# A CIN recommender tower on one core: batch rows gathered as 64, seven times 128 and 64, into two slots

## The chip, the core and the metric

The kernel runs on one core of a Trainium2 chip. The metric is the device time of one execution in microseconds (us), lower is better. Every engine of the core (TensorE, or PE, with its weight loads as a row of their own, PEld; VectorE, or DVE; ScalarE, or ACT; GpSimd, or POOL; SyncE, or SP, which here only issues transfers) runs its own list of instructions in order and waits for the others on semaphores.

## The reference, cut to what matters

1024 rows of a batch each carry 39 ids, one for each of 39 tables with 16 numbers per entry. The gathered fields go through three layers that multiply every field with every feature of the layer below (the sums over the 16 numbers are kept), and the sums, together with 16 dense inputs, through a small top network.

```python
e = jnp.stack([tbl_0[ids[:, 0]], ..., tbl_38[ids[:, 38]]], axis=1)      # 1024 x 39 x 16
def _cin_layer(X0, Xi, W, b):
    Wr = W.reshape(H, F0_, Fi)
    return jnp.einsum('hjk,bjd,bkd->bhd', Wr, X0, Xi) + b[None, :, None]
X0 = embedded_features; Xi = X0
for W, b in Ws:                            # three layers, 128 features each
    Xi = _cin_layer(X0, Xi, W, b)
    res.append(Xi.sum(axis=2))
h = jnp.concatenate([z, dense_ctx], axis=1)
h = jnp.maximum(h @ W_top1 + b_top1, 0.0)
h = jnp.maximum(h @ W_top2 + b_top2, 0.0)
y = h @ W_top3
```

## The kernel before, in words

**Tiles, chunks and parts.** 128 columns of a matmul are 8 batch rows times 16 numbers: that is a tile, and there are 128 tiles (0 to 127). Four tiles are a chunk (32 batch rows, 512 columns, 32 chunks, 0 to 31). Sixteen tiles, so four chunks, are a block of 128 batch rows (8 blocks, `BT`). Chunk q holds tiles 4q to 4q+3. The rows of the batch come from the tables in parts; in the kernel before a part is a block of 128 rows.

**From the ids to the operands.** SP loads the ids of a part (`load_ids`, L203). POOL issues one indirect transfer for each of the 39 fields (`gather`, L304): it fetches one table row of 64 bytes per batch row into `e_land`, one batch row per partition. SP writes `e_land` to a scratch tensor in HBM in three pieces of 13 fields, the first 20 fields a second time behind the last (`store_fields`, L208 and L212; five transfers, counted by `e_stored`). From there SP loads, chunk by chunk, `x0a` (L220; two slots) and seven times `x0s` (L225; one slot for each of the seven), with the fields shifted against each other. There is one set of `ids_sb` and of `e_land`, so the gathers of part b+1 wait until part b is in the scratch tensor.

**The chunk's way.** VectorE multiplies `x0a` with each `x0s` (`pair_products`, L677, seven a chunk), TensorE multiplies the products with the first layer's weights (L390), and at one place in a chunk it transposes `x0a` (L381) so that ScalarE can copy the fields as per-row scales (`e_sc`). The first layer's result is split into two float32r parts. For chunk q+1 all of this stands in the instruction lists between the work on the tiles of chunk q: the seven pair products of chunk q+1 are spread over chunk q, the first ahead of VectorE's work on tile 4q, and the transposes of chunk q+1 stand in TensorE's list behind the third bank of tile 4q.

**The second layer, tile by tile.** TensorE makes ten banks a tile (L410, L411 and L412 are the three products of a bank), and there are five banks of PSUM for them. Six of the ten are scaled and summed by VectorE (L708 to L713); four are scaled by ScalarE into `prods` (L580) and summed by POOL. POOL's work for a tile is `add_banks` (three additions of 128x512, L321, which wait for ScalarE), then its gathers, then `finish_tile` (L325, L328, L333, whose result `x2t` TensorE reads for the third layer two tiles later, L421). ScalarE waits with the `prods` of a tile until POOL has added those of the tile before. The third layer and the top network of a block run during the sixteen tiles after it (L435 to L463).

**Order of the gathers on POOL.** At the start 39 gathers of part 0, then, once the ids of part 1 are there and part 0 is stored, 15 of part 1; the other 24 of part 1 follow in threes in tiles 0 to 7. From then on part b is gathered in threes in thirteen tiles, from the eleventh tile of block b-2 (tiles 11, 27, ...) to the eighth of block b-1 (tiles 23, 39, ...), so the tiles 8 to 10 of each block have none:

```python
for n in range(TILES):
    i, u = divmod(n, TPB)
    if u == TPB - EARLY and i + 2 < BT:
        pool.wait_ge(ids_loaded, (i + 3) * 16)
        pool.wait_ge(e_stored, (i + 2) * STORES)
    add_banks(n)
    ...                                  # three gathers, where the tile has any
    finish_tile(n)
```

**Order on SP.** Part 0 is stored, then chunks 0 and 1 are loaded. After that SP goes through the chunks: at chunk q it loads chunk q+2, and at the third chunk of a block it first stores the next part and waits for it. Each load waits for the pair products that free its slot.

**Ahead of the first tile** TensorE transposes the weights of the three layers (L365) and works out a bias (L483).

Of the kernel before, what the change touches and what calls it, by code (L numbers as in the profile page):

```python
# [6 lines left out]
I32 = mybir.dt.int32  # L7
# [4 lines left out]
P = 128  # L12
B = 1024
F = 39
D = 16
H = 128
BT = B // P
# [3 lines left out]
CH = 4  # L21
TILES = B * D // P
CHUNKS = TILES // TPC
TPB = TPC * CH
CB = TPC * TB
# [6 lines left out]
ROW = B * D  # L32
# [24 lines left out]
TL_USES = 5  # L57

PART = 13
GATHERS = 3  # L60
EARLY = 5
EARLY_FIELDS = GATHERS * EARLY
STORES = 16 * 5


def fields(k):
# [7 lines left out]
def cin_tower(nc, dense_ctx, ids, tables, W_top1, b_top1, W_top2, b_top2, W_top3,  # L74
              W0, b0, W1, b1, W2, b2, out):
    x0_dram = nc.dram_tensor("x0_scratch", (F + WRAP, ROW), F32, kind="Internal").ap()
    ctx = ExitStack()
    with ctx:
        def sb(name, shape, dt=F32):
            return ctx.enter_context(nc.sbuf_tensor(name, shape, dt))  # L80
# [4 lines left out]
        def sem(name):  # L85
            return ctx.enter_context(nc.semaphore(name))

        ident = sb("ident", [P, P])
        mask = sb("mask", [P, TB])
        ids_sb = sb("ids_sb", [P, F], I32)  # L90
        e_land = sb("e_land", [P, F, D])
        e_sc = sb("e_sc", [P, 2, TPC, F])
        x0a = sb("x0a", [PR, 2, 512])
        x0s = sb("x0s", [P, T0, 512])
# [55 lines left out]
        bias_done = sem("bias_done")  # L150
        bias_mm = sem("bias_mm")
        setup_done = sem("setup_done")
        ids_loaded = sem("ids_loaded")
        gathered = [sem(f"gathered{n}") for n in range(3)]
        e_stored = sem("e_stored")
        a_loaded = [sem("a_loaded0"), sem("a_loaded1")]
        b_loaded = [sem(f"b_loaded{t}") for t in range(T0)]
# [21 lines left out]
        def wait(eng, s, value):  # L179
            if value > 0:  # L180
                eng.wait_ge(s, value)
# [12 lines left out]
        def parts(p):  # L194
            return p * PART, (p + 1) * PART

        @block.sync
        def _(sp):
            def load_ids(b):
                if b:  # L200
                    for p in range(3):
                        sp.wait_ge(gathered[p], b * 16 * PART)
                sp.dma_start(ids_sb[:, :], ids[b * P:(b + 1) * P, :]).then_inc(ids_loaded, 16)  # L203

            def store_fields(b, p):
                f0, f1 = parts(p)
                sp.wait_ge(gathered[p], (b + 1) * 16 * PART)
                sp.dma_start(bass.AP(tensor=x0_dram.tensor, offset=x0_dram.offset + f0 * ROW + b * P * D,  # L208
                                     ap=[[D, P], [ROW, f1 - f0], [1, D]]), e_land[:, f0:f1, :]).then_inc(e_stored, 16)
                f1 = min(f1, WRAP)  # L210
                if f0 < f1:
                    sp.dma_start(bass.AP(tensor=x0_dram.tensor, offset=x0_dram.offset + (F + f0) * ROW + b * P * D,  # L212
                                         ap=[[D, P], [ROW, f1 - f0], [1, D]]), e_land[:, f0:f1, :]).then_inc(e_stored, 16)

            def load_x0a(q):

                wait(sp, pairs_made, (q - 1) * T0)
                if q >= 2:
                    sp.wait_ge(gr_ready, esc_use(q - 2) + 1)
                sp.dma_start(x0a[:, q % 2, :], bass.AP(tensor=x0_dram.tensor, offset=x0_dram.offset + q * 512,  # L220
                                                       ap=[[ROW, F], [0, SPT], [1, 512]])).then_inc(a_loaded[q % 2], 16)

            def load_x0s(q, t):
                wait(sp, pairs_made, (q - 1) * T0 + t + 1)
                sp.dma_start(x0s[0:PR, t, :], bass.AP(tensor=x0_dram.tensor, offset=x0_dram.offset + SPT * t * ROW + q * 512,  # L225
                                                      ap=[[ROW, F], [ROW, SPT], [1, 512]])).then_inc(b_loaded[t], 16)

            def load_dense(k):

                wait(sp, tl_ready, tl_use(k - 1, 1) if k else 0)  # L230
                sp.dma_start(dn[:, :], dense_ctx[k * P:(k + 1) * P, :]).then_inc(dense_loaded, 16)

            def store_y(k):
                sp.wait_ge(tl_done, tl_use(k, TL_USES))
                sp.dma_start(out[k * P:(k + 1) * P, :].rearrange("b o -> o b"), y_sb[:, :]).then_inc(y_free, 16)

            load_ids(0)
            w0v = W0.rearrange("h (a k) -> h a k", k=F)
            w0xv = w0x[:, 0:FX * F].rearrange("p (a k) -> p a k", k=FX)
            sp.dma_start(w0xv[:, :, 0:F], w0v).then_inc(w0_loaded, 16)  # L240
            sp.dma_start(w0xv[:, :, F:FX], w0v[:, :, 0:FX - F]).then_inc(w0_loaded, 16)
            sp.dma_start(w0y[:, 0:F * F], W0).then_inc(w0_loaded, 16)
            sp.dma_start(w0y[:, F * F:FX * F], W0[:, 0:(FX - F) * F]).then_inc(w0_loaded, 16)
            sp.dma_start(w1raw[:, 0:F * H], W1).then_inc(w1_loaded, 16)
            with nc.allow_non_contiguous_dma(reason="biases and the last layer's weights, once"):
                sp.dma_start(b0c[:, :], b0.rearrange("(p o) -> p o", o=1)).then_inc(small_loaded, 16)
                sp.dma_start(b1rep[:, :], b1.rearrange("(o h) -> o h", o=1).to_broadcast([P, H])).then_inc(small_loaded, 16)
                sp.dma_start(b2c[:, :], b2.rearrange("(p o) -> p o", o=1)).then_inc(small_loaded, 16)
                sp.dma_start(bt1[:, :], b_top1.rearrange("(m p) -> p m", p=P)).then_inc(small_loaded, 16)
                sp.dma_start(bt2[:, :], b_top2.rearrange("(m p) -> p m", p=P)).then_inc(small_loaded, 16)  # L250
                sp.dma_start(wt3[:, :], W_top3.rearrange("(m p) o -> p (m o)", p=P)).then_inc(small_loaded, 16)
            sp.dma_start(wt1[:, :, :], W_top1[0:3 * H, :].rearrange("(k p) n -> p k n", p=P)).then_inc(small_loaded, 16)
            sp.dma_start(wt1d[:, :], W_top1[3 * H:3 * H + ND, :]).then_inc(small_loaded, 16)
            sp.dma_start(wt2[:, :, :], W_top2.rearrange("(k p) n -> p k n", p=P)).then_inc(small_loaded, 16)
            sp.dma_start(w2raw[:, 0:F * H], W2).then_inc(w2_loaded, 16)

            for p in range(3):
                store_fields(0, p)
            load_ids(1)

            sp.wait_ge(wtr, 2)
            sp.wait_ge(e_stored, STORES)
            load_x0a(0)
            for t in range(T0):
                load_x0s(0, t)
            load_x0a(1)
            for t in range(T0):
                load_x0s(1, t)

            for q in range(CHUNKS):  # L270
                i, c = divmod(q, CH)
                if c == 0:
                    load_dense(i)
                if c == 2 and i >= 1:
                    store_y(i - 1)
                if c == 2 and i + 1 < BT:
                    for p in range(3):
                        store_fields(i + 1, p)
                    if i + 2 < BT:
                        load_ids(i + 2)  # L280
                    sp.wait_ge(e_stored, (i + 2) * STORES)
                if q + 2 < CHUNKS:
                    load_x0a(q + 2)
                    for t in range(T0):
                        load_x0s(q + 2, t)
            store_y(BT - 1)
            sp.wait_ge(y_free, 16 * (BT + 1))

        @block.gpsimd
        def _(pool):  # L290
# [9 lines left out]
            pool.affine_select(out=mask[:, :], in_=mask[:, :], compare_op=ALU.is_ge, fill=0.0,  # L300
                               base=D - 1, pattern=[[D, TB]], channel_multiplier=-1).then_inc(consts_done, 1)

            def gather(f):
                pool.indirect_dma_start(out=e_land[:, f, :], out_offset=None, in_=tables[f],  # L304
                                        in_offset=bass.IndirectOffsetOnAxis(ap=ids_sb[:, f:f + 1], axis=0),
                                        ).then_inc(gathered[f // PART], 16)

            pool.wait_ge(ids_loaded, 16)
            for f in range(F):
                gather(f)  # L310
            pool.wait_ge(ids_loaded, 32)
            pool.wait_ge(e_stored, STORES)
            for f in range(EARLY_FIELDS):
                gather(f)

            def add_banks(n):
                for e in range(NA - 1):
# [16 lines left out]

            for n in range(TILES):
                i, u = divmod(n, TPB)
                if u == TPB - EARLY and i + 2 < BT:
                    pool.wait_ge(ids_loaded, (i + 3) * 16)
                    pool.wait_ge(e_stored, (i + 2) * STORES)
                add_banks(n)  # L340
                if u >= TPB - EARLY and i + 2 < BT:
                    for m in range(GATHERS):
                        gather((u - TPB + EARLY) * GATHERS + m)
                if i + 1 < BT:
                    for f in range(EARLY_FIELDS + u * GATHERS, min(EARLY_FIELDS + (u + 1) * GATHERS, F)):
                        gather(f)
                finish_tile(n)

        @block.tensor
# [403 lines left out]
```

## Time and profile before

| | |
|---|---|
| median of three runs | 1375.97 us (1375.07 to 1376.07) |
| the profiled execution | 1375.65 us, its span 1373.9 us |
| TensorE busy | 1313.0 us, 96% of the span |
| POOL busy | 1078.7 us, 79% |
| VectorE busy | 1022.7 us, 74% |
| ScalarE busy | 754.1 us, 55% |
| indirect transfers (L304) | 312, mean 977 ns on POOL |

The span runs from the first to the last instruction; some 1.8 us of the time lie around it. All times within the kernel are counted from the start of the span. A matmul's record overlaps the next one's, so the distance between starts is the pace. The share of an engine is a mean over stretches that differ: the first 73 us, in which the weights are made ready and the first rows fetched, the long middle, and the last block's tail. A gather's row on POOL is how long POOL is at it; the table rows that it fetches land later.

### The profile page before, as it was taken

Reading aid. Unit: us, or ns where it says so; the run is one execution under the profiler, and the core shown is the slowest. Engines: PE = TensorE matmul, PEld = TensorE weight load, DVE = VectorE, ACT = ScalarE, POOL = GpSimd, SP = SyncE. Lnnn points to the kernel's source line nnn. Section 1 sums busy time; section 2 is a strip of 40 time slices with the busy share of each in tenths; the row PEclk is TensorE's granted clock in tenths of the full one; section 3 lists DMA queues with packets and bytes.
Section 4 is the critical chain, followed back from the end, with each engine's and each line's share of the span. In section 5 each row is a group of like instructions: output and inputs, shape, how many; then the busy total and the mean of one; then the engine's idle time right before and its main releaser. Section 6 shows DMA issues by size and latency. Waiting matters only on the chain.

```text
span 1373.9 us, 21764 instructions
## 1 busy us (share of the span) xinstructions
PE 1313.0 (96%) x5941; PEld 1013.0 (74%) x5941; DVE 1022.7 (74%) x3266; ACT 754.1 (55%) x2593; POOL 1078.7 (79%) x1090
## 2 busy tenths in 40 slices
PE   2499999999999999999999999999999999999997
PEld 2367677877778777787778777787777877787786
DVE  2178798768887688768877688776887868876881
ACT  2155565456655466546655556555665556655672
POOL 7678888887888878888788878888788886654672
PEclk9699999999999999999999999999999999999999
DMA  9431311113111131213202131111312122021000
GB/s 267 87 110 49 62 59 49 49 38 79 52 53 46 30 79 45 67 52 49 61 25 73 45 78 49 58 41 29 79 53 66 45 25 84 30 71 43 1 1 1
DMA packets 119818, 78.26 MB, mean 57 GB/s; under 512 B 83192, under 2 KB 88832, under 8 KB 119440
## 3 DMA queue, kind: packets, MB, share of 16 engines
q1 hardware_dynamic: 109712, 74.30, 19.4%
q0 software_dynamic: 9984, 2.58, 2.0%
q8 instruction: 47, 0.77, 0.2%
q14 instruction: 75, 0.61, 0.1%
HBM read 72.97 MB, written 3.87 MB: 56 GB/s over the span
## 4 chain that ended last, share of the span: by engine, by line
PE 86%; POOL 7%; DVE 3%; issue 2%; ACT 1%; DMA 1%; SPq 0%; POOLq 0%; DVEq 0%; ACTq 0%
PE y L410 19%; PE y L412 19%; PE y L411 19%; PE l L390 13%; PE tl L435 5%; PE gr L421 5%; POOL e_land L304 5%; DVE acc L713 2%; PE gr L381 1%; POOL psum L321 1%; PE tl L456 1%; PE tl L448 1%; PE tl L445 1%; POOL total L328 1%; POOL psum L325 1%
## 5 line engine op out<-in xcount | busy, mean ns | idle before, releaser
L580 ACT ACTIVATE prods<-y,e_sc 128x128 f32<-128x128 f32 x2048 | 583.5, 372 | 532.1 <-PE y L412 400.0
L713 DVE SCALAR_TENSOR_TENSOR acc<-y,e_sc,acc 128x128 f32<-128x128 f32 x2688 | 738.3, 341 | 183.8 <-PE y L412 181.7
L410 PE MATMUL y<-w1hi,x1hi 128*128 128x512 f32 (+1 forms) x1280 | 594.5, 464 | 6.2 <-DVE acc L713 4.1
L412 PE MATMUL y<-w1hi,x1lo 128*128 128x512 f32 (+1 forms) x1280 | 494.6, 386 | 0.0
L411 PE MATMUL y<-w1lo,x1hi 128*128 128x512 f32 (+1 forms) x1280 | 494.5, 386 | 0.0
L321 POOL TENSOR_TENSOR psum<-psum,prods 128x512 f32<-128x512 f32 x256 | 349.2, 1364 | 126.7 <-ACT prods L580 102.7
L304 POOL DMA_INDIRECT e_land<-in_tbl,ids_sb x312 | 304.9, 977 | 88.6 <-issue 63.8
L410 PEld LDWEIGHTS y<-w1hi,x1hi 128*128 128x128 f32 x1280 | 240.9, 188 | 94.5 <-issue 22.0
L411 PEld LDWEIGHTS y<-w1lo,x1hi 128*128 128x128 f32 x1280 | 241.3, 189 | 76.2 <-issue 35.9
L412 PEld LDWEIGHTS y<-w1hi,x1lo 128*128 128x128 f32 x1280 | 240.2, 188 | 49.0
L390 PE MATMUL l<-pairs,w0t 117*128 117x512 f32 x448 | 230.6, 598 | 0.2 <-DVE pairs L677 0.2
L677 DVE TENSOR_TENSOR pairs<-x0a,x0s 117x512 f32<-117x512 f32 x224 | 201.2, 898 | 21.6 <-DMA x0s<-x_scratch 20.1
L321 POOL TENSOR_TENSOR psum<-prods 128x512 f32<-128x512 f32 x128 | 166.8, 1303 | 29.8 <-ACT prods L580 29.6
L328 POOL TENSOR_TENSOR total<-psum,acc 128x256 f32<-128x256 f32 x128 | 102.8, 803 | 10.0
L708 DVE SCALAR_TENSOR_TENSOR acc<-y,e_sc,b1rep 128x128 f32<-128x128 f32 x128 | 44.2, 345 | 80.2 <-POOL total L328 54.6
L325 POOL TENSOR_TENSOR psum<-psum 128x256 f32<-128x256 f32 x128 | 97.5, 762 | 4.7
L390 PEld LDWEIGHTS l<-pairs,w0t 117*128 117x128 f32 x448 | 85.3, 191 | 20.2 <-issue 3.8
L421 PE MATMUL gr<-diag,x2t 128*128 128x320 f32 x256 | 91.0, 437 | 5.8 <-POOL x2t L333 4.2
L435 PEld LDWEIGHTS tl<-gram,w2T 128*128 128x128 f32 x624 | 84.5, 194 | 13.3 <-issue 5.1
L559 ACT ACTIVATE diag<-e_sc,mask 128x156 f32<-128x156 f32 x256 | 88.3, 435 | 0.0
L435 PE MATMUL tl<-gram,w2T 128*128 128x128 f32 x624 | 86.2, 278 | 0.5 <-ACT dnT L596 0.5
L421 PEld LDWEIGHTS gr<-diag,x2t 128*128 128x128 f32 x256 | 47.7, 189 | 43.6 <-issue 33.1
(57 smaller groups left out, 520.6 us busy)
## 6 DMA issues: line engine op xcount, KB each, us to landing
x0s<-x_scratch SPq DMA_DIRECT2D x224, 234.0 KB
x0a<-x_scratch SPq DMA_DIRECT2D x32, 234.0 KB
e_land<-in_tbl,ids_sb POOLq DMA_INDIRECT x312, 2.4
gram<-in_L_rec_W SPq DMA_DIRECT2D x2, 2496.0 KB, 12.0
x_scratch<-e_land SPq DMA_DIRECT2D x32, 104.0 KB, 3.9
w2T<-in_L_rec_W SPq DMA_DIRECT2D x2, 760.5 KB, 7.9
wt<-in_W_top SPq DMA_DIRECT2D x1, 768.0 KB
w2T<-in_L_rec_W SPq DMA_DIRECT2D x2, 370.5 KB, 7.8
```

Of the source, the lines that this page charges most:

```text
L304: pool.indirect_dma_start(out=e_land[:, f, :], out_offset=None, in_=tables[f], in_offset=bass.IndirectOffsetOnAxis(ap=ids_sb[:, f:f + 1], ...
L321: pool.tensor_tensor(psum4[:, :], left, prods[:, e + 1, :], ALU.add).then_inc(prods_added, 1)
L328: pool.tensor_tensor(total[:, :], psum2[:, :], acc[:, n % 2, :, :].rearrange("p m h -> p (m h)"), ALU.add).then_inc(folded, 1)
L390: pe.matmul(l0[:, :], lhsT=w0t[:, t, :], rhs=pairs[:, m % P_SLOTS, :], start=(t == 0), stop=(t == T0 - 1)).then_inc(l0_mm, 1)
L410: pe.matmul(bank[:, 0:w], lhsT=hi, rhs=w1hi[:, cols], start=True, stop=False)
L411: pe.matmul(bank[:, 0:w], lhsT=hi, rhs=w1lo[:, cols], start=False, stop=False)
L412: pe.matmul(bank[:, 0:w], lhsT=lo, rhs=w1hi[:, cols], start=False, stop=True).then_inc(ready, 1)
L421: pe.matmul(gr[:, 0:TB * JX], lhsT=x2t[:, n % X2_SLOTS, :], rhs=diag[:, q % 2, d, :, :].rearrange("p b j -> p (b j)"), start=True, stop=Tr ...
L435: ins = pe.matmul(tl[:, 0:P], lhsT=w2T[:, j, :], rhs=gram[k % 2][:, j, :], start=(j == 0), stop=(j == F - 1))
L580: ins = act.activation(prods[:, e, j * H:(j + 1) * H], bank[:, j * H:(j + 1) * H], ACT.Copy, scale=e_sc[:, q % 2, d, k * JB + j:k * JB + j ...
L677: dve.tensor_tensor(pairs[:, m % P_SLOTS, :], x0a[:, q % 2, :], x0s[0:PR, t, :], ALU.mult)\
L713: ins = dve.scalar_tensor_tensor(a, yj, x, a, ALU.mult, ALU.add)
```

## The change

The batch is cut into nine parts: rows 0 to 63 (two chunks), then seven times 128, then the last 64. Part 0 is thus chunks 0 and 1, part 1 chunks 2 to 5, part g chunks 4g-2 to 4g+1. `ids_sb` and `e_land` have two slots, used in turn, with semaphores of their own. The ids of parts 0 and 1 are loaded at the start. There are 351 gathers in place of 312, 78 of them of 64 rows. Behind the 39 of part 0 POOL issues 20 of part 1 without waiting for part 0 to be stored; the other 19 follow in tiles 0 to 3, five a tile and four in the last. Part g from 2 on is gathered in threes in the thirteen tiles that end with tile 16(g-1): tiles 4 to 16, 20 to 32, ..., 100 to 112. SP stores part g at chunk 4g-4, ahead of the loads of chunk 4g-2 (for part 1 that is at chunk 0, for chunk 2). The other engines' lists are what they were. Line numbers behind L59 grow by 20 to 26.

```diff
+FIRST = 2
+PARTS = [(0, FIRST * CB)] + [(FIRST * CB + p * P, min(FIRST * CB + (p + 1) * P, B)) for p in range(BT)]
+NP = len(PARTS)
+
+AHEAD, PER_TILE = 20, 5
 GATHERS = 3
-EARLY = 5
-EARLY_FIELDS = GATHERS * EARLY
+def part_of(q):
+    return 0 if q < FIRST else 1 + (q - FIRST) // CH
+
+def gathers_at(n):
+    if n * PER_TILE < F - AHEAD:
+        return 1, range(AHEAD + n * PER_TILE, min(AHEAD + (n + 1) * PER_TILE, F))
+    last = -(-n // TPB) * TPB
+    g, k = 1 + last // TPB, n - last + F // GATHERS - 1
+    if 2 <= g < NP and k >= 0:
+        return g, range(k * GATHERS, (k + 1) * GATHERS)
+    return 0, range(0)
...
-        ids_sb = sb("ids_sb", [P, F], I32)
-        e_land = sb("e_land", [P, F, D])
+        ids_sb = sb("ids_sb", [P, 2, F], I32)
+        e_land = sb("e_land", [P, 2, F, D])
...
-            def load_ids(b):
-                if b:
+            def load_ids(g):
+                r0, r1 = PARTS[g]
+                if g >= 2:
                     for p in range(3):
-                        sp.wait_ge(gathered[p], b * 16 * PART)
-                sp.dma_start(ids_sb[:, :], ids[b * P:(b + 1) * P, :]).then_inc(ids_loaded, 16)
+                        sp.wait_ge(gathered[g % 2][p], g // 2 * 16 * PART)
+                sp.dma_start(ids_sb[0:r1 - r0, g % 2, :], ids[r0:r1, :]).then_inc(ids_loaded[g % 2], 16)
...
             load_ids(0)
+            load_ids(1)
...
             for p in range(3):
                 store_fields(0, p)
-            load_ids(1)
...
-                if c == 2 and i + 1 < BT:
+                if q + 2 < CHUNKS and part_of(q + 2) != part_of(q + 1):
+                    g = part_of(q + 2)
+                    if g + 1 < NP:
+                        load_ids(g + 1)
                     for p in range(3):
-                        store_fields(i + 1, p)
-                    if i + 2 < BT:
-                        load_ids(i + 2)
-                    sp.wait_ge(e_stored, (i + 2) * STORES)
+                        store_fields(g, p)
+                    sp.wait_ge(e_stored, (g + 1) * STORES)
...
-            pool.wait_ge(ids_loaded, 16)
+            pool.wait_ge(ids_loaded[0], 16)
             for f in range(F):
-                gather(f)
-            pool.wait_ge(ids_loaded, 32)
-            pool.wait_ge(e_stored, STORES)
-            for f in range(EARLY_FIELDS):
-                gather(f)
+                gather(0, f)
+            pool.wait_ge(ids_loaded[1], 16)
+            for f in range(AHEAD):
+                gather(1, f)
...
                 add_banks(n)
-                if u >= TPB - EARLY and i + 2 < BT:
-                    for m in range(GATHERS):
-                        gather((u - TPB + EARLY) * GATHERS + m)
-                if i + 1 < BT:
-                    for f in range(EARLY_FIELDS + u * GATHERS, min(EARLY_FIELDS + (u + 1) * GATHERS, F)):
-                        gather(f)
+                g, wanted = gathers_at(n)
+                if g >= 2 and wanted.start == 0:
+                    pool.wait_ge(ids_loaded[g % 2], (g // 2 + 1) * 16)
+                    pool.wait_ge(e_stored, (g - 1) * STORES)
+                for f in wanted:
+                    gather(g, f)
                 finish_tile(n)
```

POOL's list before, from the first gather to the end of tile 0 (`x2t` is a tile's last instruction, `64x16` or `128x16` the rows and numbers that a gather fetches):

```order
L304 DMA e_land<-in_tbl,ids_sb 128x16 x54
L321 TENSOR_TENSOR psum<-prods 128x512
L321 TENSOR_TENSOR psum<-psum,prods 128x512 x2
L304 DMA e_land<-in_tbl,ids_sb 128x16 x3
L325 TENSOR_TENSOR psum<-psum 128x256
L328 TENSOR_TENSOR total<-psum,acc 128x256
L333 TENSOR_TENSOR x2t<-total 128x128
```

The same stretch of POOL's list in the changed kernel:

```order
L330 DMA e_land<-in_tbl,ids_sb 64x16 x39
L330 DMA e_land<-in_tbl,ids_sb 128x16 x20
L346 TENSOR_TENSOR psum<-prods 128x512
L346 TENSOR_TENSOR psum<-psum,prods 128x512 x2
L330 DMA e_land<-in_tbl,ids_sb 128x16 x5
L350 TENSOR_TENSOR psum<-psum 128x256
L353 TENSOR_TENSOR total<-psum,acc 128x256
L358 TENSOR_TENSOR x2t<-total 128x128
```

The first 39 gathers fetch half the rows, five more of the next part stand ahead of tile 0, and tile 0 has five gathers in place of three.

SP's list before, from the loads of chunk 1 to those of chunk 3 and on to the store of part 1 (`x_scratch` is the scratch tensor, `x0a` and `x0s` a chunk's operands, `dn` the dense inputs):

```order
L220 DMA x0a<-x_scratch 117x1x512
L225 DMA x0s<-x_scratch 117x1x512 [waits pairs_made] x7
L231 DMA dn<-in_dense_ctx 128x16
L220 DMA x0a<-x_scratch 117x1x512 [waits gr_ready,pairs_made]
L225 DMA x0s<-x_scratch 117x1x512 [waits pairs_made] x7
L220 DMA x0a<-x_scratch 117x1x512 [waits gr_ready,pairs_made]
L225 DMA x0s<-x_scratch 117x1x512 [waits pairs_made] x7
L208 DMA x_scratch<-e_land 128x13x16 [waits gathered0]
```

SP's list in the changed kernel, from the loads of chunk 1 to those of chunk 2:

```order
L244 DMA x0a<-x_scratch 117x1x512
L249 DMA x0s<-x_scratch 117x1x512 [waits pairs_made] x7
L255 DMA dn<-in_dense_ctx 128x16
L224 DMA ids_sb<-in_ids 128x39 [waits gathered2_0,gathered1_0,gathered0_0]
L230 DMA x_scratch<-e_land 128x13x16 [waits gathered0_1]
L235 DMA x_scratch<-e_land 128x13x16
L230 DMA x_scratch<-e_land 128x13x16 [waits gathered1_1]
L235 DMA x_scratch<-e_land 128x7x16
L230 DMA x_scratch<-e_land 128x13x16 [waits gathered2_1]
L244 DMA x0a<-x_scratch 117x1x512 [waits gr_ready,pairs_made,e_stored]
L249 DMA x0s<-x_scratch 117x1x512 [waits pairs_made] x7
```

Before, the loads of chunks 2 and 3 stand ahead of the store of part 1; now that store, with its wait for all 39 gathers of part 1, stands ahead of the loads of chunk 2.

## Rows read from the trace of the kernel before

**Rows 1.** The page: busy engines, and the gathers' group (busy us, mean ns).
```profile
PE 1313.0 (96%) x5941; PEld 1013.0 (74%) x5941; DVE 1022.7 (74%) x3266; ACT 754.1 (55%) x2593; POOL 1078.7 (79%) x1090
...
L304 POOL DMA_INDIRECT e_land<-in_tbl,ids_sb x312 | 304.9, 977 | 88.6 <-issue 63.8
```

**Rows 2.** Chain of waits, first rows to first tile: start us, us, what.
```profile
52.04 2.24 DMA e_land<-in_tbl,ids_sb
54.29 2.62 DMA x_scratch<-e_land
56.97 0.97 SPq L220
...
61.89 0.70 DVE pairs L677
...
72.96 0.47 PE y L410
```

**Rows 3.** Timeline, TensorE and VectorE: start us, us, engine, line, [idle before <-releaser].
```profile
60.53 1.71 PE L381 MATMUL gr<-ident,x0a 117*128 117x39 f32 x7 [17.71 <-DMA x0a<-x_scratch]
...
109.97 0.99 PE L381 MATMUL gr<-ident,x0a 117*128 117x39 f32 x8
...
109.11 0.68 DVE L677 TENSOR_TENSOR pairs<-x0a,x0s 117x512 f32<-117x512 f32 x1
```

**Rows 4.** Timeline, POOL: end of the first gathers, tile 0, tile 2.
```profile
57.67 0.94 POOL L304 DMA_INDIRECT e_land<-in_tbl,ids_sb  x1 [4.69 <-DMA ids_sb<-in_ids]
...
78.64 1.29 POOL L321 TENSOR_TENSOR psum<-prods 128x512 f32<-128x512 f32 x1 [2.05 <-ACT prods L580]
...
84.40 0.96 POOL L304 DMA_INDIRECT e_land<-in_tbl,ids_sb  x1
...
100.60 1.28 POOL L321 TENSOR_TENSOR psum<-prods 128x512 f32<-128x512 f32 x1
102.03 2.74 POOL L321 TENSOR_TENSOR psum<-psum,prods 128x512 f32<-128x512 f32 x2
104.92 0.96 POOL L304 DMA_INDIRECT e_land<-in_tbl,ids_sb  x1 [0.15 <-DVE acc L713]
106.18 0.94 POOL L304 DMA_INDIRECT e_land<-in_tbl,ids_sb  x1 [0.30 <-issue]
...
108.38 0.76 POOL L325 TENSOR_TENSOR psum<-psum 128x256 f32<-128x256 f32 x1
...
110.45 0.45 POOL L333 TENSOR_TENSOR x2t<-total 128x128 f32<-128x128 f32 x1
```

**Rows 5.** Stretches around TensorE's restart: stretch, its us, busy by engine, PEclk, DMA.
```profile
50.00:60.50 10.50, 0.00 (x0) 0.00 (x0) 0.00 (x0) 0.00 (x0) 4.59 (x6) 0.50 0.26 51
...
66.00:68.00 2.00, 2.00 (x4) 0.86 (x3) 0.71 (x2) 0.00 (x0) 1.39 (x3) 0.63 0.91 249
68.00:70.00 2.00, 2.00 (x6) 0.90 (x5) 1.36 (x2) 0.00 (x0) 1.70 (x2) 1.00 0.94 268
```

**Rows 6.** Timeline, TensorE: the transposes in tiles 24, 32, 40, 104 and 120.
```profile
312.28 0.99 PE L381 MATMUL gr<-ident,x0a 117*128 117x39 f32 x8
...
384.96 0.99 PE L381 MATMUL gr<-ident,x0a 117*128 117x39 f32 x8
...
473.59 0.99 PE L381 MATMUL gr<-ident,x0a 117*128 117x39 f32 x8
...
1120.36 0.99 PE L381 MATMUL gr<-ident,x0a 117*128 117x39 f32 x8
...
1280.89 0.99 PE L381 MATMUL gr<-ident,x0a 117*128 117x39 f32 x8
```

**Rows 7.** Timeline, POOL: the last addition of tiles 24, 28, 29 and 32.
```profile
325.60 0.45 POOL L333 TENSOR_TENSOR x2t<-total 128x128 f32<-128x128 f32 x1
...
365.54 0.46 POOL L333 TENSOR_TENSOR x2t<-total 128x128 f32<-128x128 f32 x1
...
375.63 0.46 POOL L333 TENSOR_TENSOR x2t<-total 128x128 f32<-128x128 f32 x1
...
406.69 0.46 POOL L333 TENSOR_TENSOR x2t<-total 128x128 f32<-128x128 f32 x1
```

More of the change, by code:

```diff
@@ L59 @@
 PART = 13
-GATHERS = 3
-EARLY = 5
-EARLY_FIELDS = GATHERS * EARLY
-STORES = 16 * 5
+STORES = 16 * 5
+FIRST = 2
+PARTS = [(0, FIRST * CB)] + [(FIRST * CB + p * P, min(FIRST * CB + (p + 1) * P, B)) for p in range(BT)]
+NP = len(PARTS)
+AHEAD, PER_TILE = 20, 5
+GATHERS = 3
+def part_of(q):
[8 more added lines that the diff above has]
+    return 0, range(0)
 def fields(k):
@@ L152, in cin_tower @@
         setup_done = sem("setup_done")
-        ids_loaded = sem("ids_loaded")
-        gathered = [sem(f"gathered{n}") for n in range(3)]
+        ids_loaded = [sem("ids_loaded0"), sem("ids_loaded1")]
+        gathered = [[sem(f"gathered{n}_{s}") for n in range(3)] for s in range(2)]
         e_stored = sem("e_stored")
@@ L198, in _, with store_fields @@
         def _(sp):
-            def load_ids(b):
-                if b:
+            def load_ids(g):
+                r0, r1 = PARTS[g]
+                if g >= 2:
                     for p in range(3):
-                        sp.wait_ge(gathered[p], b * 16 * PART)
-                sp.dma_start(ids_sb[:, :], ids[b * P:(b + 1) * P, :]).then_inc(ids_loaded, 16)
-            def store_fields(b, p):
+                        sp.wait_ge(gathered[g % 2][p], g // 2 * 16 * PART)
+                sp.dma_start(ids_sb[0:r1 - r0, g % 2, :], ids[r0:r1, :]).then_inc(ids_loaded[g % 2], 16)
+            def store_fields(g, p):
                 f0, f1 = parts(p)
-                sp.wait_ge(gathered[p], (b + 1) * 16 * PART)
-                sp.dma_start(bass.AP(tensor=x0_dram.tensor, offset=x0_dram.offset + f0 * ROW + b * P * D,
-                                     ap=[[D, P], [ROW, f1 - f0], [1, D]]), e_land[:, f0:f1, :]).then_inc(e_stored, 16)
+                r0, r1 = PARTS[g]
+                sp.wait_ge(gathered[g % 2][p], (g // 2 + 1) * 16 * PART)
+                sp.dma_start(bass.AP(tensor=x0_dram.tensor, offset=x0_dram.offset + f0 * ROW + r0 * D,
+                                     ap=[[D, r1 - r0], [ROW, f1 - f0], [1, D]]),
+                             e_land[0:r1 - r0, g % 2, f0:f1, :]).then_inc(e_stored, 16)
                 f1 = min(f1, WRAP)
                 if f0 < f1:
-                    sp.dma_start(bass.AP(tensor=x0_dram.tensor, offset=x0_dram.offset + (F + f0) * ROW + b * P * D,
-                                         ap=[[D, P], [ROW, f1 - f0], [1, D]]), e_land[:, f0:f1, :]).then_inc(e_stored, 16)
+                    sp.dma_start(bass.AP(tensor=x0_dram.tensor, offset=x0_dram.offset + (F + f0) * ROW + r0 * D,
+                                         ap=[[D, r1 - r0], [ROW, f1 - f0], [1, D]]),
+                                 e_land[0:r1 - r0, g % 2, f0:f1, :]).then_inc(e_stored, 16)
             def load_x0a(q):
@@ L301, in _, with gather @@
                                base=D - 1, pattern=[[D, TB]], channel_multiplier=-1).then_inc(consts_done, 1)
[L303 to L306, printed above, removed]
-            pool.wait_ge(ids_loaded, 16)
-            for f in range(F):
-                gather(f)
-            pool.wait_ge(ids_loaded, 32)
-            pool.wait_ge(e_stored, STORES)
-            for f in range(EARLY_FIELDS):
-                gather(f)
+            def gather(g, f):
+                n = PARTS[g][1] - PARTS[g][0]
+                pool.indirect_dma_start(out=e_land[0:n, g % 2, f, :], out_offset=None, in_=tables[f],
+                                        in_offset=bass.IndirectOffsetOnAxis(ap=ids_sb[0:n, g % 2, f:f + 1], axis=0),
+                                        ).then_inc(gathered[g % 2][f // PART], 16)
+            pool.wait_ge(ids_loaded[0], 16)
+            for f in range(F):
+                gather(0, f)
+            pool.wait_ge(ids_loaded[1], 16)
+            for f in range(AHEAD):
+                gather(1, f)
             def add_banks(n):
@@ L336, in _ @@
                 i, u = divmod(n, TPB)
-                if u == TPB - EARLY and i + 2 < BT:
-                    pool.wait_ge(ids_loaded, (i + 3) * 16)
-                    pool.wait_ge(e_stored, (i + 2) * STORES)
                 add_banks(n)
-                if u >= TPB - EARLY and i + 2 < BT:
-                    for m in range(GATHERS):
-                        gather((u - TPB + EARLY) * GATHERS + m)
-                if i + 1 < BT:
-                    for f in range(EARLY_FIELDS + u * GATHERS, min(EARLY_FIELDS + (u + 1) * GATHERS, F)):
-                        gather(f)
+                g, wanted = gathers_at(n)
[4 more added lines that the diff above has]
+                    gather(g, f)
                 finish_tile(n)
```

## The prediction, made before the changed kernel ran

> **What bounds the kernel now.** I read the page first, then the chain of waits and the timelines of the first 140 us, then the same places of TensorE and POOL in later blocks. The page shows TensorE busy in 96% of the span and POOL, with 312 gathers of 977 ns, in 79% [rows 1]. A mean over the span hides two things. First, ahead of the first tile TensorE stands idle for 17.71 us, weights ready, until it can transpose the first chunk's fields [rows 3]. The chain there runs through POOL: the 39th gather starts at 52.04 us, lands 2.24 us later, the store takes 2.62 us, the loads follow, the first pair product starts at 61.89 and the first tile at 72.96 [rows 2]. Second, in a tile with three gathers POOL is about as slow as TensorE: from 366.00 to 376.09 (the ends of two rows of x2t), so 10.1 us a tile [rows 7], against 72.68 us for eight tiles of TensorE, 9.1 us each, from tile 24 to tile 32 [rows 6]. POOL falls behind there and catches up in the three tiles without gathers and under the top network.
>
> **The change part by part, against the profiled execution of 1375.65 us** (0.3 us under the median of the runs, which changes nothing here).
>
> *Fewer rows first.* The 39 gathers of part 0 fetch 64 rows each. With 128 rows one gather follows the other after 1.25 us, 0.95 us of work and 0.30 us to the next [rows 4]. The trace has no gather of fewer rows. At one end the price doesn't depend on rows: 1.25 us, nothing gained. At the other the 0.95 us halves: 0.78 us, 39 x 0.47 = 18.3 us, of which TensorE can use the 17.7 us that it is idle [rows 3]. The nearest row of another kind, POOL's addition, takes 1.28 us for 512 columns and 0.76 us for 256 [rows 4], so half the work costs 59% there; but that work runs over columns, and fewer rows of a gather are fewer partitions. I take the middle, 1.0 us, and so 39 x 0.25 = 9.75 us earlier. Landing, store and loads of chunk 0 I leave at their times [rows 2].
>
> The Trainium skill speaks against even that: its page "DMA: Bandwidth & Descriptors", section "Anatomy of one DMA — SWDGE (gpsimd) path", has descriptor generation as small and only slowly growing with the number of descriptors. By it the gather stays near 1.25 us and the 9.75 us fall away; no row here has two sizes of gather to judge by.
>
> *Twenty gathers of part 1 ahead of tile 0.* Before, POOL idles 4.69 us for the store of part 0 and then issues 15 [rows 4]; now it goes on at once. In the times of before (all of what follows moves earlier by the gain above) the 20 run from 53.3 us to 53.3 + 20 x 1.25 = 78.3 us, and POOL's first addition starts at 78.64 us [rows 4]. They fit. The dropped wait for the store costs nothing either way, as there are two slots.
>
> *Nineteen more in tiles 0 to 3, and SP's wait for them.* This is the dear part. Tile 0's additions are over and its first gather starts at 84.40 us. Additions take 4.3 us a tile (100.60 to 104.92), a gather 1.25 us, the finish of a tile 2.5 us (108.38 to the end of 110.45's row) [rows 4]. So:
> - tile 0: 84.4 + 5 x 1.25 + 2.5 = 93.15
> - tile 1: + 4.3 + 6.25 + 2.5 = 106.2
> - tile 2: the same, 119.25
> - tile 3: + 4.3, and its fourth gather starts 3 x 1.25 us after the first: 127.3 us.
>
> Behind that gather stand landing, store, SP's wait and the loads of chunk 2, the same steps as at the start: there the transposes began 60.53 - 52.04 = 8.49 us and the first pair product 61.89 - 52.04 = 9.85 us after the last gather's start [rows 2, 3]. So chunk 2's transposes can start at 135.8 us and its first pair product at 137.2 us. Before, they ran at 109.97 us and 109.11 us [rows 3]. Both stand in order in their engines' lists, TensorE's behind the third bank of tile 4, VectorE's ahead of its first bank. So everything behind them stops: PSUM's five banks are full, ScalarE and POOL run dry. TensorE is 135.8 - 110.0 = 25.8 us late. POOL's own lateness in these tiles (13.05 us a tile in place of the 10.3 from 100.60 to 110.90) lies within that wait and is not added. Bounds: 22 us, if the landing and the store are quicker with nothing else on the queues, and 29 us, if VectorE's 28 us set the pace.
>
> *Restart.* While TensorE did nothing from 50.0 to 60.5 us its granted clock was 0.50, the 1.2 GHz level; it was still 0.63 on the mean of 66 to 68 us and full at 68 [rows 5]. After some 20 us without work at tile 4 I expect the same 7 us at half pace: at most 3.5 us, and nothing if VectorE, which is behind too, sets the pace. I take 3.
>
> *After the stall* POOL has no work left over, but tiles 4 to 16 all have three gathers, thirteen tiles on end. Before, these tiles were the same for POOL but for tiles 8 to 10, which it entered with a large backlog. I count no difference for these.
>
> *Thirteen tiles on end in the later blocks.* Before, gathers stand in the eleventh tile of a block to the eighth of the next; now from the fifth tile to the first of the next. From tile 24 to 32 POOL now has gathers in all. Measure POOL's backlog by the end of a tile's last addition minus TensorE's transposes of the same tile: 326.05 - 312.28 = 13.8 us at tile 24, a tile without gathers, and 407.15 - 384.96 = 22.2 us at tile 32 [rows 6, 7]. That much cost little: sixteen tiles, 24 to 40, take 473.59 - 312.28 = 161.3 us with gathers and 1280.89 - 1120.36 = 160.5 us without, 0.8 us [rows 6]. Now tile 24 has gathers (+3.5 us, 104.92 to 108.38 [rows 4]): 17.3 us, and eight tiles add 8 x 10.1 - 72.7 = 8.1 us: 25.4 us at tile 32, 3.2 us more. ScalarE and then TensorE wait that long; behind it tiles 33 to 35 are free of gathers, so the 0.8 us go. Net 2.4 us (an estimate), at tiles 32, 48, 64, 80 and 96: 12 us, bounds 0 (TensorE's slack absorbs it) and 16. At tile 112 the gathers have 64 rows and before had none: nothing at 1.0 us, 3 us at 1.25 us.
>
> *The rest.* The loads of the parts from 2 on move to the first chunk of a block. Their last gather is in tile 16, and chunk 6's products stand at tile 20: four tiles, 40 us, against a backlog of 22 us and the 10 us of landing, store and load. Nothing. A second list of ids ahead of the weights on SP costs nothing, since TensorE is idle behind the weights.
>
> **Sum:** 1375.65 - 9.75 + 25.8 + 3 + 12 = 1406.7 us, told as 1407.
>
> **The rivals.**
> - *A gather of 64 rows costs what one of 128 does.* For it: one instruction, one set-up. Against: POOL's additions scale. Then the gain is nil and tile 112 loses 3 us: 1375.65 + 25.8 + 3 + 12 + 3 = 1419 us. By the Trainium skill's section above it would go so.
> - *It costs by the row.* Then the gain is the whole idle time: 1375.65 - 17.7 + 40.8 (the three losses) = 1399 us. For it: the rows, one address each, are what differs between gathers. Against: the fixed 0.30 us between gathers, and some set-up within the 0.95 us.
> - *Chunk 2's rows come in time* (the other side). The place is SP's wait for the store of part 1. If the last gather of part 1 started by 109.97 - 8.49 = 101.5 us, nothing would stall and the 25.8 + 3 us would go: 1378 us, or 1370 us if gathers go by the row. So it decides at 101.5 us. Against: even if the nineteen gathers cost nothing, additions and finishes alone put the last one at 84.4 + 3 x 6.8 = 104.8 us, and 20 of 39 gathers is all that fits ahead of tile 0. Only if POOL's records overstate how long a gather holds it up could this be.
>
> **How the numbers follow.** The forecast (1.0 us) has 0.45, the price that doesn't depend on rows 0.27, the price by the row 0.22, rows in time 0.04 (half of it within 0.2%, about what a measurement of this kernel can tell from no change), something else 0.02, which I put half on faster and half on the slower side's far end. Faster 0.04, same 0.03, slower 0.93. The stall's bounds (22 to 29), the restart's (0 to 3.5) and the blocks' (0 to 16) carry the case by the row down to some 1390 us and the case without gain up to some 1421 us: 1390 to 1421 us holds eight in ten.
>
> **What would show each step.** A gather of 64 rows in the first 39 rows of POOL's timeline: its distance to the next, 1.0 us or 0.78 or 1.25. The first tile's start, 72.96 us less 39 times the difference. A wait of VectorE's pair products and TensorE's transposes for the loads of chunk 2 of some 25 us, with the granted clock at 0.50 in it. Chunk 2's transposes 63 us after the first tile's start. Sixteen tiles from tile 40 to 56 taking about 163.7 us in place of 161.3. The prediction is wrong in its main step if that wait is under 10 us, and wrong in the last if later blocks take what they took.

## The result, and the profile after

The changed kernel takes 1434.08 us (median of five runs, 1433.99 to 1438.12) against 1375.97 us before: 1.0436 times as long, with a 95% interval of 1.0424 to 1.0448. It is slower, as forecast, by 58 us and not by 31: the time lies outside the range of 1390 to 1421 us. The profiled execution took 1433.99 us, its span is 1432.3 us, 58.4 us more than the span before.

The page of the changed kernel, busy time and the gathers' group:

```profile
PE 1330.1 (93%) x5941; PEld 1012.5 (71%) x5941; DVE 1009.9 (71%) x3266; ACT 750.6 (52%) x2593; POOL 1112.2 (78%) x1129
...
L330 POOL DMA_INDIRECT e_land<-in_tbl,ids_sb x351 | 344.1, 980 | 93.0 <-issue 70.3
```

POOL is busy 33 us longer, about the 39 more gathers, and its share of the span falls all the same [rows 1]. TensorE's row shows 17 us more of busy time for the same 5941 matmuls, so it is not more work; time at half clock is part of it, and the rest is not explained here.

**The first rows.** POOL's timeline of the changed kernel, the last two gathers of 64 rows and two of 128 behind them (start us, us, idle before), and its chain of waits into the first tile:

```profile
48.96 0.90 POOL L330 DMA_INDIRECT e_land<-in_tbl,ids_sb  x1 [0.30 <-issue]
50.17 0.90 POOL L330 DMA_INDIRECT e_land<-in_tbl,ids_sb  x1 [0.30 <-issue]
...
52.64 0.95 POOL L330 DMA_INDIRECT e_land<-in_tbl,ids_sb  x1 [0.30 <-issue]
53.89 0.94 POOL L330 DMA_INDIRECT e_land<-in_tbl,ids_sb  x1 [0.30 <-issue]
```
```profile
50.17 2.12 DMA e_land<-in_tbl,ids_sb
52.30 2.34 DMA x_scratch<-e_land
...
59.74 0.70 DVE pairs L700
...
70.48 0.47 PE y L433
```

Half the rows save 0.04 us of 0.94, so one gather follows the other after 1.21 us in place of 1.25. The last of the first 39 starts at 50.17 us and not at 52.04, and the first tile at 70.48 us and not at 72.96 [rows 2]: 2.5 us gained, 1.9 by the gathers and 0.6 between the last gather and the first tile.

**The stall at tile 4.** The chain of waits of the changed kernel around it, then TensorE's and VectorE's timelines, then stretches of it (stretch, us, busy by engine PE, PEld, DVE, ACT, POOL, then PEclk):

```profile
123.06 2.19 DMA e_land<-in_tbl,ids_sb
...
125.28 2.61 DMA x_scratch<-e_land
...
127.90 3.40 DMA x0a<-x_scratch
...
131.43 1.90 PE gr L404 x8
```
```profile
111.67 0.39 PE L435 MATMUL y<-w1hi,x1lo 128*128 128x512 f32 x1
131.43 1.90 PE L404 MATMUL gr<-ident,x0a 117*128 117x39 f32 x8 [19.37 <-DMA x0a<-x_scratch]
...
132.49 0.69 DVE L700 TENSOR_TENSOR pairs<-x0a,x0s 117x512 f32<-117x512 f32 x1 [22.00 <-issue]
```
```profile
126.00:131.00 5.00, 0.00 (x0) 0.00 (x0) 0.00 (x0) 0.00 (x0) 0.09 (x1) 0.50 0.41 86
...
133.10:135.50 2.40, 2.40 (x8) 2.12 (x8) 2.40 (x11) 0.30 (x1) 0.00 (x0) 0.50 0.74 217
136.30:140.00 3.70, 3.70 (x15) 2.60 (x14) 1.86 (x7) 1.70 (x8) 1.27 (x1) 0.99 0.82 266
```

The last gather of part 1 starts at 123.06 us; landing, store and load follow one another, and TensorE's transposes for chunk 2 start at 131.43 us, 61.0 us after the first tile. Before, they stood 37.0 us after it [rows 2, 3]. TensorE is without work for 19.4 us. The other 4.6 us of the difference lie ahead of that: in tile 3 TensorE waits 2.0 us for a bank, behind VectorE, which waits 4.1 us for POOL's additions, and from 105.4 to 108.8 us its mean granted clock is 0.53. VectorE waits 22 us. The granted clock goes to the 1.2 GHz level in the wait and is back at 2.4 GHz from 136.3 us on, 4.9 us after the restart.

**The later blocks.** TensorE's transposes in tiles 24, 28, 32, 40 and 120 of the changed kernel, and POOL's last addition of tiles 24, 28 and 32:

```profile
340.02 0.99 PE L404 MATMUL gr<-ident,x0a 117*128 117x39 f32 x8
...
376.73 0.99 PE L404 MATMUL gr<-ident,x0a 117*128 117x39 f32 x8
...
416.80 0.99 PE L404 MATMUL gr<-ident,x0a 117*128 117x39 f32 x8
...
506.69 0.99 PE L404 MATMUL gr<-ident,x0a 117*128 117x39 f32 x8
...
1338.99 0.99 PE L404 MATMUL gr<-ident,x0a 117*128 117x39 f32 x8
```
```profile
357.35 0.46 POOL L358 TENSOR_TENSOR x2t<-total 128x128 f32<-128x128 f32 x1
...
398.55 0.45 POOL L358 TENSOR_TENSOR x2t<-total 128x128 f32<-128x128 f32 x1
...
439.79 0.46 POOL L358 TENSOR_TENSOR x2t<-total 128x128 f32<-128x128 f32 x1
```

Three stretches between transposes of the same tile hold the whole loss [rows 6]:

| | before | after | more |
|---|---|---|---|
| start to tile 24 | 312.28 | 340.02 | 27.7 us |
| tile 24 to tile 120 | 968.61 | 998.97 | 30.4 us |
| tile 120 to the end | 93.0 | 93.3 | 0.3 us |

Sixteen tiles take 166.7 us (340.02 to 506.69) against 161.3 us before and 160.5 us without gathers [rows 6]. POOL's backlog, by the measure of the prediction, is 357.81 - 340.02 = 17.8 us at tile 24 and 399.00 - 376.73 = 22.3 us at tile 28, what it was at tile 32 before; four tiles later it is 23.5 us, so it has stopped growing, and TensorE loses in its place.

Waits for POOL, first of the changed kernel and then of the kernel before (engine, line, waited for: us, times, longest):

```profile
ACT prods L603 <- POOL psum L346: 199.5, 54, 5.5
...
DVE acc L731 <- POOL total L353: 105.4, 53, 4.1
```
```profile
ACT prods L580 <- POOL psum L321: 126.1, 50, 4.9
...
DVE acc L708 <- POOL total L328: 54.6, 34, 2.9
```

ScalarE waits for POOL's additions for 199.5 us in place of 126.1, and VectorE, for a free slot of its sums, 105.4 us in place of 54.6.

### The profile page after: what moved, and what is told of

Read it like the earlier page. It is cut to its first block, busy times and chain, and to the rows that moved or that the text cites. A ratio compares the mean times of both kernels' runs of the same rounds, so it can differ in the third digit from the quotient of the medians.

```text
span 1432.3 us, 21809 instructions
## 1 busy us (share of the span) xinstructions
PE 1330.1 (93%) x5941; PEld 1012.5 (71%) x5941; DVE 1009.9 (71%) x3266; ACT 750.6 (52%) x2593; POOL 1112.2 (78%) x1129
## 4 chain that ended last, share of the span: by engine, by line
PE 63%; POOL 23%; DVE 6%; issue 5%; ACT 2%; DMA 1%; POOLq 0%; SPq 0%; DVEq 0%; ACTq 0%
PE y L433 14%; PE y L435 13%; PE y L434 13%; POOL e_land L330 10%; PE l L413 10%; POOL psum L346 7%; PE tl L458 5%; DVE acc L736 4%; PE gr L444 3%; POOL psum L350 2%; POOL total L353 2%; ACT prods L603 1%; PE tl L479 1%; PE gr L404 1%; POOL x2t L358 1%
## 5 line engine op out<-in xcount | busy, mean ns | idle before, releaser
L346 POOL TENSOR_TENSOR psum<-psum,prods 128x512 f32<-128x512 f32 x256 | 344.9, 1347 | 138.7 <-ACT prods L603 112.3
L330 POOL DMA_INDIRECT e_land<-in_tbl,ids_sb x351 | 344.1, 980 | 93.0 <-issue 70.3
L700 DVE TENSOR_TENSOR pairs<-x0a,x0s 117x512 f32<-117x512 f32 x224 | 187.5, 837 | 40.9 <-issue 22.0
L346 POOL TENSOR_TENSOR psum<-prods 128x512 f32<-128x512 f32 x128 | 167.8, 1311 | 38.4 <-ACT prods L603 38.3
L731 DVE SCALAR_TENSOR_TENSOR acc<-y,e_sc,b1rep 128x128 f32<-128x128 f32 x128 | 44.5, 348 | 133.1 <-POOL total L353 105.4
L353 POOL TENSOR_TENSOR total<-psum,acc 128x256 f32<-128x256 f32 x128 | 98.1, 766 | 10.0
L350 POOL TENSOR_TENSOR psum<-psum 128x256 f32<-128x256 f32 x128 | 100.8, 787 | 4.1
```

The lines of the kernel that those rows point to most:

```text
L330: pool.indirect_dma_start(out=e_land[0:n, g % 2, f, :], out_offset=None, in_=tables[f], in_offset=bass.IndirectOffsetOnAxis(ap=ids_sb[0:n, ...
L346: pool.tensor_tensor(psum4[:, :], left, prods[:, e + 1, :], ALU.add).then_inc(prods_added, 1)
L350: pool.tensor_tensor(psum2[:, :], psum4[:, 0:2 * H], psum4[:, 2 * H:4 * H], ALU.add).then_inc(folded, 1)
L700: dve.tensor_tensor(pairs[:, m % P_SLOTS, :], x0a[:, q % 2, :], x0s[0:PR, t, :], ALU.mult)\
```

## The experiments

All were timed in three rounds beside the kernel before, whose median was 1376.84 us in the first four and 1376.37 us in the other three.

**e1_gaps: the three tiles without gathers at tiles 8 to 10 of a block.**

```diff
...
+    b, u = divmod(n, TPB)
+    if n <= TPB:
+        g, k = 2, n - 4
+    elif u == 0:
+        g, k = b + 1, 12
+    elif u <= 7:
+        g, k = b + 2, u - 1
+    elif u >= 11:
+        g, k = b + 2, u - 4
+    else:
+        return 0, range(0)
...
```

> The changed kernel, but from part 3 on the 13 tiles with gathers do not stand in one row: they are tiles 1 to 7 and 11 to 16 counted from a block's first tile, so tiles 8 to 10 are free, as in the kernel before. Number, size and price of the gathers stay, and so does the late chunk 2. Theory A (POOL paces TensorE because thirteen tiles in a row have gathers): sixteen tiles from tile 33 on take about 161.3 us again in place of 166.7, six times 5 us, so about 1404 us (1400 to 1410). Theory B (39 more gathers on POOL cost, wherever they stand): 1434 us, at most 3 less.

Measured: 1405.48 us, 1.0211 (1.0194 to 1.0228). Theory A. The transposes in tiles 24 and 40 of this kernel:

```profile
340.85 0.99 PE L413 MATMUL gr<-ident,x0a 117*128 117x39 f32 x8
...
502.24 0.99 PE L413 MATMUL gr<-ident,x0a 117*128 117x39 f32 x8
```

Sixteen tiles take 161.4 us again, and 28.6 us are gone with the same 351 gathers. Up to tile 24 nothing has moved (340.85 against 340.02). So the 30 us of the later blocks come from where the gathers stand, not from how many there are.

It is not the row of thirteen that is gone, though a part's gathers are now cut in two: in the later blocks of this kernel, of the changed one and of the one before, thirteen tiles with gathers follow one another and then three without. The edit moves the three from tiles 1 to 3 of a block back to tiles 8 to 10. There TensorE's tile is short: 9.1 us in tiles 8 to 15, 72.68 us for the eight, against 11.1 us in tiles 0 to 7, 88.63 us [rows 6]. POOL's tile with gathers takes 10.3 us, so POOL falls behind in the first kind alone. All eight of these have gathers in the changed kernel, five here and in the kernel before. From 380 to 430 us the gathers are 21.1% of the chain of waits in the changed kernel and 3.8% in this one.

**e2_all_ahead: all of part 1 ahead of tile 0.**

```diff
-AHEAD, PER_TILE = 20, 5
+AHEAD, PER_TILE = 39, 5
```

> The changed kernel with all 39 gathers of part 1 ahead of tile 0, none in tiles 0 to 3. Theory A (POOL needs 78 gathers before chunk 2, and TensorE can't run far ahead of POOL): chunk 2 is in time, but POOL's first addition comes 19 x 1.25 = 24 us later and TensorE stands about 20 us in tile 0 or 1 in place of tile 4; tiles 1 to 3 are then quicker. 1422 to 1434 us. Theory C (only the place of the wait on SP costs, POOL's time is hidden): the 26 us go, 1408 us.

Measured: 1430.97 us, 1.0395 (1.0378 to 1.0413). Theory A. POOL's first addition of this kernel, and TensorE in tile 1:

```profile
101.77 0.94 POOL L330 DMA_INDIRECT e_land<-in_tbl,ids_sb  x1 [0.30 <-issue]
102.74 1.27 POOL L346 TENSOR_TENSOR psum<-prods 128x512 f32<-128x512 f32 x1
```
```profile
105.30 0.79 PE L433 MATMUL y<-w1hi,x1hi 128*128 128x512 f32 x1 [20.14 <-ACT prods L603]
```

Chunk 2 is in time now, and TensorE stands 20.1 us in tile 1 in place of 19.4 us in tile 4. The stall has moved, not gone: POOL has to issue 78 gathers within the first chunks whatever their order, and TensorE can't run further ahead of POOL's additions than the one set of `prods` and its five banks allow.

**e3_first96: 96 rows first.**

```diff
-FIRST = 2
+FIRST = 3
```

> The changed kernel with 96 rows (three chunks) first, then seven times 128 and 32: the same 351 gathers in the same tiles of POOL's list, but part 1 is needed for chunk 3, whose products stand at tile 8, not at tile 4. Theory A (the stall at tile 4 is the late part 1): no stall, 26 us less, and the first tile up to 1 us later: 1406 to 1411 us. Theory B or any other cause of the first 30 us (two slots, 64 rows): 1430 us or more. A gather of 96 rows takes 0.92 us and one of 32 rows 0.88 us if the 0.04 us from 64 to 128 rows is a price by the row.

Measured: 1421.73 us, 1.0339 (1.0319 to 1.0359): 12 us less than the changed kernel where 26 were expected. Theory A is right about the place and wrong about the size. TensorE in tile 4 of this kernel:

```profile
111.69 0.99 PE L404 MATMUL gr<-ident,x0a 117*128 117x39 f32 x8
...
117.01 0.76 PE L433 MATMUL y<-w1hi,x1hi 128*128 128x512 f32 x1 [3.04 <-DVE acc L736]
```

The transposes at tile 4 no longer wait. But at the sixth bank of the tile TensorE waits for VectorE, and from there to tile 17 POOL sets the pace, with ScalarE waiting for it 54.0 us from 111 to 328 us: tiles 0 to 16 all have gathers, and the transposes of tile 24 come at 327.8 us, 15.5 us after those before. In the changed kernel the 19 us of idle TensorE had let POOL work off its backlog. A stall and a backlog of the same engine overlap; taking away one leaves most of the other. The price of a gather by rows is as foreseen: 0.92 us with 96 rows, and with 32 rows, in the last part,

```profile
1162.06 0.87 POOL L330 DMA_INDIRECT e_land<-in_tbl,ids_sb  x1 [0.30 <-issue]
```

**e4_parts128: parts of 128 rows, two slots, gathers spread.**

```diff
-FIRST = 2
+FIRST = 4
...
+SHARE = (2, 3, 3, 3, 4, 3, 5, 3, 2, 2, 2, 1, 1, 2, 2, 1)     # gathers in the 16 tiles of a block
+LAST = 8
...
+    if n <= LAST:
+        f = AHEAD + 2 * n + (n > 0)
+        return 1, range(f, f + 2 + (n == 0))
+    b, u = divmod(n, TPB)
+    g = b + 2 if u > LAST else b + 1
+    first = TPB * (g - 2) + LAST + 1
+    f = sum(SHARE[m % TPB] for m in range(first, n))
...
```

> Two slots kept, but eight parts of 128 rows (312 gathers): 20 of part 1 ahead of tile 0, two a tile in tiles 0 to 8, and the later parts over all sixteen tiles, one to five a tile, more where the top network lengthens TensorE's tile. Theory A: neither a late part nor a row of tiles in which POOL is slower than TensorE, so the kernel before less what POOL costs it there (about 6 us in tiles 4 to 16 and 0.8 us a block): 1362 to 1370 us. Theory B (number of gathers): that of the kernel before, 1376 us.

Measured: 1369.35 us, 0.9943 (0.9926 to 0.996): 0.6% less than the kernel before, which is small but clear of the noise, and 65 us less than the changed kernel. Theory A. The run changes the size of the parts, the number of gathers and their places together, so it doesn't tell what each is worth; it does show that two slots by themselves need not cost anything. ScalarE's wait for POOL is what shrank most (126.1 us before):

```profile
ACT prods L610 <- POOL psum L353: 70.3, 36, 3.4
```

The transposes of tile 24 come at 306.38 us, 5.9 us sooner than before, and those of tile 40 at 467.51 us: 161.1 us for the block against 161.3. What is gained comes nearly all from tiles 4 to 16, in which POOL had fallen behind in the kernel before.

**e5_gaps_late: the three tiles without gathers at tiles 5 to 7 of a block.**

```diff
-    elif u <= 7:
+    elif u <= 4:
...
-    elif u >= 11:
+    elif u >= 8:
```

> As the run with gaps (13 tiles of gathers a part, not in one row), but from part 3 on the three free tiles are the sixth to eighth of a block (tiles 5 to 7 of it), so tiles 8 to 16 have gathers on end as in the changed kernel. Theory A1 (what costs is the row of gather tiles 8 to 16, where TensorE's own tile is under 9.5 us): about as slow as the changed kernel, 1430 to 1437 us. Rival A2 (any break in the thirteen lets POOL catch up): about as fast as with the free tiles 8 to 10, 1405 us.

Measured: 1430.26 us, 1.0391 (1.0373 to 1.0408). Theory A1: three free tiles help little if they stand where TensorE is slow under the top network (46.2 us for the tiles 4 to 7 of a block, 11.6 us a tile). Tiles 8 to 15 all have gathers again, and sixteen tiles take 165.7 us (342.03 to 507.72).

**e6_first96_gaps: both.** The edits of e1_gaps and e3_first96 together.

> 96 rows first and the gaps of the first run (free tiles 8 to 10 of a block from part 3 on). Theory E (the 96 rows took away the stall at tile 4, but only 12 us of its 26 were the kernel's own loss, since POOL's backlog in tiles 4 to 16 takes the rest): the two gains add, 1421.7 - 28.6 = 1393 us (1390 to 1397), and the first tile of the second block still starts 12 us sooner than in the changed kernel. Rival F (the smaller gain of the 96 rows is lost again in the later blocks, by loads that come late): more than 1400 us, or under 1385 us if the gaps cure that too.

Measured: 1399.56 us, 1.0177 (1.0159 to 1.0195). Neither range: the first blocks gain what theory E says (the transposes of tile 24 at 328.91 us against 340.85 in e1_gaps), but 6 us are lost again later, as rival F has it. POOL's timeline of this kernel in tile 17, and SP's:

```profile
268.23 0.96 POOL L339 DMA_INDIRECT e_land<-in_tbl,ids_sb  x1 [2.73 <-DVE acc L745]
```
```profile
250.34 14.80 SPq L258 DMA_DIRECT2D x0s<-x_scratch  x7
265.25 0.46 SPq L233 DMA_DIRECT2D ids_sb<-in_ids  x1
```

With 96 rows first the ids of the next part stand on SP behind the loads of another chunk, which take until 265.1 us; they are issued at 265.25 us, and the gaps' schedule asks for the first gather just there. The row puts the 2.73 us down to VectorE, whose sums POOL doesn't need for a gather; by the order of events it is the ids. The first gather of every later part, in tiles 33, 49, 65, 81 and 97, starts after such a wait too, of 2.7 to 3.7 us; in e1_gaps these gathers, and that of tile 17, start after 0.15 us. That is read from the rows: no run has 96 rows first and the ids in time.

**e8_deep: more room between the engines.**

```diff
-        prods = sb("prods", [P, NA, JB * H])
-        acc = sb("acc", [P, 2, 2, H])
+        prods = sb("prods", [P, 2 * NA, JB * H])
+        acc = sb("acc", [P, 3, 2, H])
...
-                wait(act, prods_added, (n - 1) * (NA - 1) + max(e, 1))
+                if n >= 2:
+                    wait(act, prods_added, (n - 2) * (NA - 1) + max(e, 1))
...
-                    wait(dve, folded, 2 * (n - 1))
+                    wait(dve, folded, 2 * (n - 2))
```

> The changed kernel with three slots of VectorE's sums in place of two and two sets of ScalarE's products in place of one, so that both can run a tile further ahead of POOL. Theory A3 (POOL's backlog is bounded by those buffers, and a row of nine slow tiles asks for some 6 us more than they hold): the losses of the later blocks go wholly or in large part, 1395 to 1415 us. Rival G (TensorE itself waits for POOL's result of two tiles before, just behind these waits): 1 us a block at most, 1425 to 1434 us.

Measured: 1422.76 us, 1.0334 (1.0317 to 1.0351), 11 us less and between both. TensorE's weight loads for the third layer wait:

```profile
PEld gr L444 <- POOL x2t L358: 50.5, 33, 4.7
```

ScalarE's and VectorE's waits for POOL have left the list of the longest, and TensorE's own wait for POOL's result of two tiles before, 50.5 us, is now among them. Sixteen tiles take 164.9 us in place of 166.7. So the buffers did bound the backlog, and some 2 us behind them stands the next bound, as rival G says; its 1 us a block at most was guessed too small.

## Why the prediction was wrong

The direction and the two places of the loss were right; two terms of the sum were mis-sized, and a third, put at nothing, was not nothing. Against the profiled time of 1433.99 us the sum of 1406.7 us is 27.3 us short.

- **The first rows** (39 x 0.25 = 9.75 us forecast): 2.5 us, 7.3 us of the miss. The step that failed is the middle taken between a price by the row and a price by the gather. The four sizes give 0.87, 0.90, 0.92 and 0.94 us for 32, 64, 96 and 128 rows, so some 0.85 us of it (an estimate from these four) doesn't depend on rows. POOL's additions, on which the other end leaned, were no guide. The rival in which a gather of 64 rows costs what one of 128 does, with 1419 us, was nearest in this step. The Trainium skill, "DMA: Bandwidth & Descriptors", section "Anatomy of one DMA — SWDGE (gpsimd) path", had descriptor generation as small and slow to grow with the number of descriptors; the trace agrees, with 0.07 us for four times the rows.
- **Twenty gathers ahead:** right. POOL went over to the additions at 76.76 us in the changed kernel, without a wait. The 4.69 us that POOL idled there before ended, by the row, with the second list of ids and not with the store [rows 4]; the sum doesn't hang on it.
- **The stall at tile 4 and the restart** (25.8 + 3 us, and nothing for tiles 5 to 16): with the start taken off, 27.7 + 2.5 = 30.2 us up to tile 24, within 1.4 us of the 28.8, but partly by luck. The transposes were forecast 62.8 us after the first tile and came 61.0 us after it, 24.0 us more than before and not 25.8. From there to tile 24 the changed kernel takes 208.6 us against 202.3, so 6.3 us more and not 3. The restart isn't the reason: tiles 4 to 8, which hold it, take 38.4 us against 39.7. Most of it lies between the transposes of tiles 12 and 16, 41.3 us against 36.0. There, in the first block, TensorE's tile is short and POOL's is not, as in the later blocks. So the step "I count no difference for these" failed, by about 5 us, and the stall came out smaller.
- **POOL's lateness in tiles 0 to 3**, not added: right for this kernel. Without the stall, in e3_first96, POOL's work in the first blocks brings tile 24 15.5 us later than before.
- **The later blocks** (five times 2.4 us, 12 us): 30.4 us, the larger part of the miss, 18.4 us. The mechanism was right (e1_gaps, e5_gaps_late); the loss was 5.4 us in the first of these blocks and 5.1 us on the mean. Three things in the step's working made it small. POOL's tile was taken as 10.1 us from a single tile; over four tiles it is (399.00 - 357.81) / 4 = 10.3 us, since the first tile of a chunk takes 10.8 us and the third 10.2, and that is 1.7 us over eight tiles. The backlog of 22.2 us was taken as one that costs little, with 0.8 us to be subtracted; it is the bound itself, it was reached at tile 28, and TensorE lost 4.1 us up to tile 32 (76.8 us against 72.7) and 1.3 us behind it (89.9 against 88.6). And tile 112 was counted as free since 64 rows were taken for cheap: with 0.90 us they are not, and there are six such blocks; the sixteen tiles of the last take 164.8 us against 160.5.
- **The rest:** right, 0.3 us behind tile 120, and no transposes behind tile 4 wait for a load.
- **The range** fell short since the blocks' upper bound, 16 us, was worked out from the same single tile. Even with every upper bound at once and no gain from the rows, the sum comes to 1375.65 + 29 + 3.5 + 16 + 3 = 1427 us; 1434 us needs the blocks at 30.

The price that doesn't depend on rows had a chance of 0.27; that case with the measured loss of the blocks, 1375.65 + 28.8 + 30.4 = 1434.9 us, is within 1 us of the result, with the luck of the stall's sum in it.

## What to carry to other kernels

A transfer whose price on its issuing engine hardly depends on its size should be as large as it can be; cutting the first part in two halves the rows and not the wait. When a second engine is nearly as slow as the first, its work has to be spread by what the first has to spare tile by tile: the same 351 gathers, thirteen tiles of every sixteen in both kernels, cost 28.6 us more when the three free tiles stand where TensorE is slow than when they stand where POOL is the slower one. And before a stall is counted as a gain to be had, look which backlog it hides: of 26 us expected at tile 4, 12 were to be had.

## What the runs showed of the hardware that was not expected

An indirect gather holds POOL for 0.87, 0.90, 0.92 and 0.94 us with 32, 64, 96 and 128 rows of 64 bytes, and 0.30 us pass to the next whatever the size. After 19.4 us without work TensorE ran at half clock, granted 0.50, for 4.9 us, less than the 7 us after 17.7 us without work at the start of the kernel before. In the changed kernel the mean granted clock was 0.53 also from 105.4 to 108.8 us, behind a wait of TensorE's of 2.0 us that ended at 103.64 us.
